# A four-row decoder layer: the order of calls in the first and the middle rows of every engine's program

**Profiler page.** One profiled execution on the slowest core, in us unless ns is written; L12 is line 12 of the kernel. 1 busy time (PEld: TensorE's weight loads), 2 busy tenths in 40 slices (PEclk: granted clock), 3 DMA queues, 4 the chain that ended last, 5 costly groups with the idle time before them and its releaser, 6 DMA issues.

```text
span 1623.6 us, 26011 instructions
## 1 busy us (share of the span) xinstructions
PE 1393.9 (86%) x6762; PEld 993.7 (61%) x6763; DVE 1108.8 (68%) x1549; ACT 936.9 (58%) x2422; POOL 493.5 (30%) x367
## 2 busy tenths in 40 slices
PE   1658998899999979999997999999853679999996
PEld 0336776554788745488873557876323557777774
DVE  2325668784978888487897758786876346666663
ACT  2445877435877833688783468777311346666652
POOL 0000001000002463100255210042442766666664
PEclk8679999999999999999998999999985789999998
DMA  7240798753268874336787425676932479999985
GB/s 270 105 145 28 197 302 205 200 138 102 59 158 228 185 201 114 106 89 160 215 207 187 102 87 128 161 190 149 233 87 93 98 156 247 237 237 230 247 189 68
DMA packets 137436, 265.44 MB, mean 163 GB/s; under 512 B 45945, under 2 KB 47434, under 8 KB 128513
## 3 DMA queue, kind: packets, MB, share of 16 engines
q0 software_dynamic: 36480, 126.75, 35.1%
q1 hardware_dynamic: 75120, 86.70, 18.2%
q10 hardware_dynamic: 25744, 50.87, 9.9%
HBM read 170.57 MB, written 46.21 MB: 134 GB/s over the span
## 4 chain that ended last, share of the span: by engine, by line
PE 42%; DMA 27%; DVE 12%; issue 10%; ACT 5%; POOL 2%; SPq 2%; POOLq 1%; DVEq 0%; ACTq 0%
DMA out<-y_ring,add_ids 14%; PE bank L671 10%; PE bank L694 7%; PE bank L654 5%; DMA y<-state 3%; DMA wout<-in_wout 3%; DMA y<-dbu 3%; PE pair L615 2%; PE pair L617 2%; PE pair L616 2%; DMA c_bc<-bc_dram 2%; PE bank L532 2%; PE pair L532 2%; DVE dbu L2033 1%; DVE state L2117 1%
## 5 line engine op out<-in xcount | busy, mean ns | idle before, releaser
L694 PE MATMUL bank<-wout,o_t 128*128 128x512 f32 x512 | 248.1, 641 | 23.5 <-DMA wout<-in_wout 19.2
L671 PE MATMUL bank<-v_aug,probs 128*128 128x129 f32 x2048 | 248.4, 276 | 7.6 <-ACT probs L1346 5.9
L671 PEld LDWEIGHTS bank<-v_aug,probs 128*128 128x128 f32 x2048 | 239.8, 192 | 23.9 <-ACT probs L1346 18.4
L2779 POOL DMA_INDIRECT lists<-entry,slot x128 | 205.1, 1603 | 100.3 <-DVE slot L2275 61.2
L1346 ACT ACTIVATE probs<-bank 128x512 f32<-128x512 f32 x256 | 152.9, 608 | 86.0 <-PE bank L654 40.0
L694 PEld LDWEIGHTS bank<-wout,o_t 128*128 128x128 f32 x512 | 103.8, 207 | 155.5 <-issue 155.1
L1355 ACT ACTIVATE decay<-delta,neg_a 128x511 f32<-128x511 f32 x256 | 165.1, 729 | 30.7 <-DVE state L2112 16.0
L2794 POOL DMA_DIRECT2D y<-dbu x32 | 29.0, 907 | 414.4 <-DVE dbu L2117 276.2
L2890 POOL DMA_INDIRECT out<-y_ring,add_ids x68 | 125.1, 1840 | 92.2 <-DMA out<-y_ring,add_ids 71.1
L2112 DVE TENSOR_TENSOR_SCAN state<-decay,state 128x1024 f32<-128x1024 f32 x64 | 144.8, 2280 | 4.9 <-ACT decay L1355 4.2
L2112 DVE TENSOR_TENSOR_SCAN dbu<-decay,dbu 128x1024 f32<-128x1024 f32 x64 | 144.3, 2279 | 5.1 <-ACT decay L1355 3.6
(11 more groups left out here) (242 smaller groups left out, 2846.1 us busy)
## 6 DMA issues: line engine op xcount, KB each, us to landing
y<-dbu POOLq DMA_DIRECT2D x32, 1024.0 KB, 9.9
wq<-wq_dram POOLq DMA_DIRECT2D x30, 1024.0 KB, 9.8
y<-state POOLq DMA_DIRECT2D x28, 1024.0 KB, 10.4
w_raw<-in_w_exp ACTq DMA_DIRECT2D x32, 768.0 KB
wout<-in_wout SPq DMA_DIRECT2D x64, 256.0 KB, 5.4
b_bc<-bc_dram SPq DMA_DIRECT2D x64, 256.0 KB, 4.4
c_bc<-bc_dram SPq DMA_DIRECT2D x64, 256.0 KB, 5.3
w_raw<-in_w_exp ACTq DMA_DIRECT2D x32, 512.0 KB
```

The lines of the kernel that those rows point to most:

```text
L671: mm = pe.matmul(bank_o[half][:, (t % 2) * (DH + 1):(t % 2 + 1) * (DH + 1)], probs[:, k, t * P:(t + 1) * P], v_aug[:, k, :], start=(k == 0 ...
L694: mm = pe.matmul((bank_o + bank_s)[t][:], o_t[:, h, t * P:(t + 1) * P], wout[:, h % 4, :], start=(h == 0), stop=(h == H - 1))
L2779: pool.indirect_dma_start(out=lists, out_offset=bass.IndirectOffsetOnAxis(ap=slot[:, t, k:k + 1].bitcast(U32), axis=0), in_=entry[:, t, :] ...
```

**Old kernel.**

- median of 3 runs: 1625.5 us (1621.89 to 1635.25)
- profiled execution: time / span: 1625.38 us / 1623.6 us
- TensorE busy: 1393.9 us (86%)
- VectorE busy: 1108.8 us (68%)
- ScalarE busy: 936.9 us (58%)
- GpSimd busy: 493.5 us (30%)
- mean granted TensorE clock: 0.933 of full speed
- DMA moved: 265.44 MB

**Reference program.**

```python
x = x + attn(layernorm(x), g_norm, Wq, Wkv, Wout, g_out)     # 16 heads of 128, one shared key and value head
x = x + ssm(ctx, layernorm(x), in_proj_w, conv_w, ...)       # state scan, 512 channels, 16 states, 512 steps
x = x + moe(layernorm(x), gate_weight, gate_up, down, alpha) # 32 experts, top 8, inner width 192
...
q = l2norm(q * 16) * 4;  k = l2norm(k) * 4;  out = softmax(q k^T) v;  out = layernorm(out @ Wout) * g_out
...
xc = causal_conv4(in_proj_w @ ctx);  u = silu(xc + conv_b)
dt, B, C = x_proj_w @ u;  delta = softplus(dt_proj_w @ dt + dt_proj_b);  A = -exp(A_log)
state = state * exp(delta * A) + (delta * u) * B;  y = sum_n(state * C) + D * u;  y = y * silu(z)
```

**Patch.** In `first_row` and `row(b, r)` of every engine's program calls are listed in another order. No call is added or left out, no function that is called changes, and `last_row` and all behind it stay. The lists are long; the diff is cut to the parts that the prediction speaks of, and one stretch of each other list.

```diff
@@ SyncE, row(b, r)
                 load_bc(b, 10)
+                load_bc(b, 11)
                 next_first(r)
-                load_bc(b, 11)
-                next_ctx(r)
                 load_bc(b, 12)
                 load_wout(b, 4)
+                load_wout(b, 6)
                 load_bc(b, 13)
+                next_ctx(r)
                 load_wout(b, 5)
-                load_wout(b, 8)
-                load_wout(b, 6)
-                load_wout(b, 9)
                 load_bc(b, 14)
                 load_wout(b, 7)
+                load_wout(b, 8)
+                load_wout(b, 9)
                 load_bc(b, 15)
...
@@ TensorE, first_row
                 scan_in(0, 2)
+                scan_in(0, 3)
                 norm_tr(0, 0)
-                scan_in(0, 3)
                 norm_tr(0, 1)
+                scan_params(0)
                 norm_tr(0, 2)
-                scan_params(0)
                 norm_tr(0, 3)
                 step_size(0, 0)
...
@@ TensorE, row(b, r)
                 out_proj(b, 3)
+                head_tr(b, 15)
                 norm_tr(r, 0)
                 out_proj(b, 4)
+                out_proj(b, 5)
                 norm_tr(r, 1)
                 norm_tr(r, 2)
-                out_proj(b, 5)
+                out_proj(b, 6)
                 norm_tr(r, 3)
-                head_tr(b, 15)
-                out_proj(b, 6)
-                q_piece(r, 0, 0)
+                out_proj(b, 7)
                 keys_values(r, 0)
                 keys_values(r, 1)
                 keys_values(r, 2)
                 keys_values(r, 3)
+                q_piece(r, 0, 0)
                 q_piece(r, 0, 1)
-                out_proj(b, 7)
                 out_proj(b, 8)
+                out_proj(b, 9)
                 scan_in(r, 0)
...
@@ ScalarE, first_row
                 neg_rates()
+                first_seed(0)
                 scan_pad(0, 0)
+                scan_pad(0, 1)
+                scan_pad(0, 2)
                 split_wkv()
+                scan_pad(0, 3)
+                scan_u(0)
+                norm_hi(0, 0)
+                norm_hi(0, 1)
                 split_wq(SPLIT_ORDER[0])
-                split_wq(SPLIT_ORDER[1])
-                scan_pad(0, 1)
-                first_seed(0)
-                scan_pad(0, 2)
-                norm_hi(0, 0)
-                split_wq(SPLIT_ORDER[2])
-                scan_pad(0, 3)
-                norm_hi(0, 1)
-                scan_u(0)
-                scan_rows(0)
                 norm_hi(0, 2)
                 norm_hi(0, 3)
+                scan_rows(0)
+                split_wq(SPLIT_ORDER[1])
                 step_parts(0, 0)
                 step_parts(0, 1)
-                split_wq(SPLIT_ORDER[3])
+                split_wq(SPLIT_ORDER[2])
                 step_parts(0, 2)
                 step_parts(0, 3)
                 value_copy(0, 0)
+                step_exp(0)
+                step_log(0)
                 key_squares(0)
+                value_copy(0, 1)
                 squares(0, 0, 0)
                 squares(0, 0, 1)
-                step_exp(0)
                 q_seed(0, "q0")
-                step_log(0)
                 q_scaled(0, 0, 0)
-                value_copy(0, 1)
                 q_scaled(0, 0, 1)
+                split_wq(SPLIT_ORDER[3])
+                key_copies(0)
...
@@ VectorE, first_row
-                split_wq(SPLIT_ORDER[0])
                 first_stats(0, 0)
...
                 convolution(0, 0)
+                convolution(0, 1)
                 first_norm(0, 2)
-                split_wq(SPLIT_ORDER[1])
                 first_norm(0, 3)
-                split_wkv()
                 norm_lo(0, 0)
                 norm_lo(0, 1)
-                split_wq(SPLIT_ORDER[2])
-                convolution(0, 1)
+                split_wkv()
+                split_wq(SPLIT_ORDER[0])
                 norm_lo(0, 2)
                 norm_lo(0, 3)
-                softplus(0)
+                split_wq(SPLIT_ORDER[1])
+                split_wq(SPLIT_ORDER[2])
                 q_norm(0, "k")
                 q_norm(0, "q0")
                 keys(0, 0)
+                keys(0, 1)
+                split_wq(SPLIT_ORDER[3])
+                q_norm(0, "q1")
+                softplus(0)
+                key_lo(0)
                 softplus_rest(0)
-                split_wq(SPLIT_ORDER[3])
-                keys(0, 1)
-                key_lo(0)
-                q_norm(0, "q1")
+                wq_stored(dve)
+                skip(0)
+                q_lows(0, 0, 2)
+                denominators(0, 0, 0)
                 softplus_log(0)
-                denominators(0, 0, 0)
                 denominators(0, 0, 1)
-                denominators(0, 1, 0)
-                q_lows(0, 0, 2)
                 softplus_sum(0)
                 scan_du(0)
-                wq_stored(dve)
-                skip(0)
...
@@ VectorE, row(b, r)
                 state_input(b, 15)
-                keys(r, 0)
-                keys(r, 1)
+                state_scan(b, 15, 0)
                 q_norm(r, "q0")
-                state_scan(b, 15, 0)
                 state_scan(b, 15, 1)
                 state_product(b, 15)
+                keys(r, 0)
                 last_sum(b)
                 conv_start(r)
                 convolution(r, 0)
+                keys(r, 1)
                 convolution(r, 1)
...
@@ GpSimd, row(b, r)
                 send_some(b - 1, 0, 3)
                 add_state(b, 5)
+                send_some(b - 1, 3, 6)
+                send_some(b - 1, 6, 9)
                 add_state(b, 6)
-                send_some(b - 1, 3, 6)
+                send_some(b - 1, 9, 12)
                 add_state(b, 7)
-                send_some(b - 1, 6, 9)
-                send_some(b - 1, 9, 12)
+                load_wq(r, 0)
                 add_state(b, 8)
```

More of the change, by code:

```diff
@@ L434, in row @@
                 load_bc(r, 0)
+                load_bc(r, 2)
+                load_wout(r, 3)
+                store_x2(b)
                 load_wout(r, 0)
-                load_bc(r, 2)
                 load_bc(r, 3)
                 load_bc(r, 4)
-                store_x2(b)
+                load_wout(r, 1)
                 load_bc(r, 5)
+                store_xf(b)
+                load_wout(r, 2)
                 next_x(r)
[L442 to L445, removed]
                 load_bc(r, 6)
@@ L780, in first_row @@
                 values(0, 0, 0)
+                values(0, 0, 1)
                 scores(0, 1, 1)
-                q_tr(0, 0, 2)
-                values(0, 0, 1)
                 scores(0, 1, 2)
-                head_tr(0, 0)
                 scores(0, 1, 3)
                 q_tr(0, 0, 3)
+                scores(0, 2, 0)
+                head_tr(0, 0)
                 values(0, 1, 0)
-                scores(0, 2, 0)
                 scores(0, 2, 1)
                 values(0, 1, 1)
+                q_piece(0, 1, 0)
                 scores(0, 2, 2)
-                q_piece(0, 1, 0)
                 scores(0, 2, 3)
                 q_piece(0, 1, 1)
+                scores(0, 3, 0)
                 values(0, 2, 0)
-                scores(0, 3, 0)
+                scores(0, 3, 1)
                 values(0, 2, 1)
                 q_piece(0, 1, 2)
-                scores(0, 3, 1)
                 scores(0, 3, 2)
@@ L810, in first_row @@
                 scores(0, 4, 0)
-                q_tr(0, 1, 2)
                 scores(0, 4, 1)
                 scores(0, 4, 2)
-                q_tr(0, 1, 3)
+                q_tr(0, 1, 2)
                 scores(0, 4, 3)
                 scores(0, 5, 0)
+                q_tr(0, 1, 3)
                 values(0, 4, 0)
+                head_tr(0, 3)
+                scores(0, 5, 1)
                 values(0, 4, 1)
-                scores(0, 5, 1)
                 q_piece(0, 2, 0)
                 scores(0, 5, 2)
-                head_tr(0, 3)
                 scores(0, 5, 3)
                 q_piece(0, 2, 1)
+                scores(0, 6, 0)
+                values(0, 5, 0)
                 head_tr(0, 4)
-                values(0, 5, 0)
-                scores(0, 6, 0)
                 scores(0, 6, 1)
@@ L831, in first_row @@
                 scores(0, 6, 2)
+                head_tr(0, 5)
                 scores(0, 6, 3)
+                scores(0, 7, 0)
                 q_piece(0, 2, 3)
-                scores(0, 7, 0)
                 values(0, 6, 0)
-                head_tr(0, 5)
                 values(0, 6, 1)
@@ L878, in row @@
                 scores(b, 11, 3)
+                values(b, 11, 0)
+                values(b, 11, 1)
+                q_tr(b, 3, 0)
                 head_tr(b, 10)
-                values(b, 11, 0)
-                q_tr(b, 3, 0)
-                values(b, 11, 1)
                 q_tr(b, 3, 1)
@@ L892, in row @@
                 scores(b, 13, 1)
+                scores(b, 13, 2)
                 head_tr(b, 11)
-                scores(b, 13, 2)
                 scores(b, 13, 3)
+                scores(b, 14, 0)
```

(176 more changed lines are left out.)

235 lines of the change are left out of this document (111 added, 124 removed).

**Predicted.** TensorE was taken as close to saturated except in the opening and the hand-over between rows. 1625.5 us, minus 20 for the opening, plus 3 for the middle rows, gave about 1608 us, range 1588 to 1638.

**Effect.** Change in run time: -3.8%.

With the change the kernel takes 1561.7 us (median of 4 runs, 1560.04 to 1568.8), beside 1623.7 us for the kernel before (4 runs, 1620.17 to 1635.25). The ratio is 0.9616, 95% interval 0.9567 to 0.9664: some 62 us less. The prediction of 1608 us had the side right and the size wrong.

The account below looks back on a forecast made before the run.

Parts of the forecast that it names:

- The opening: First row's start: statistics, convolution and silu first; scan's parameters at about 37 us, first query piece about 60; 20 us won.
- The stretch from there to the first scores: First row: key norm no longer behind the Ln, but last split and its store still gate VectorE; nothing added.
- of the 20 us won, I carry 20: First row up to the first scores: the 20 us won in the opening are carried, with nothing more for the key norm.
- TensorE carries it to the end: After the opening: the rest of a row is close to saturated, so a start won should carry to the end, 20 us.
- close to saturated: TensorE in the rest of a row, outside the opening and the hand-over between rows: nearly filled; no size given.
- The middle rows: Three rows, same work in slightly other order, only opening or closing hand-over waits; charged 1 us a row, 3 us slower.
- The rival of 1645 us: Middle rows lose some 10 us each in three rows, opening gives only 10; chance of slower by over 1% 0.19.

Follow-up runs that it names:

- the two halves alone: Two runs against the kernel before: only the lists of first_row new, 1579.6 us, ratio 0.9739; only the lists of row(b, r) new, 1612.5 us, ratio 0.9918.

**Why the prediction was right in direction and wrong in size.**

The main cause: in the first row's opening, calls that nothing soon needed stood ahead of calls that everything waited for, in lists that each engine works through in order, and TensorE, nearly saturated afterwards, could not make up for a late start. With the new order up to the first scores alone the kernel took 1577.8 us in place of 1623.4, 46 of the 62 us.

**The opening: right, sized a little low.** The prediction said that three query-weight splits on VectorE held back the second half of the convolution, and took 20 us for putting statistics, convolution and silu first, with the scan's parameters at about 37 us. They came at 33.2, and with that part alone in the new order the kernel took 1598.6 us, 25 us less.

**The stretch from there to the first scores: the step that failed.** The prediction named the key norm standing behind ScalarE's Ln, and then gave it no price, with the argument that the last split and its store would still gate VectorE ("of the 20 us won, I carry 20"). They didn't: in the kernel after, VectorE's first call behind the wait for the stores idles 0.2 us for them. Nor had they in the kernel before, where that call starts at 141.47 us right behind another, with no idle time ahead of it.

```profile
73.99 1.68 DVE L2088 TENSOR_SCALAR y<-state,d_skip 128x512 f32<-128x512 f32 x4 [0.20 <-DMA wq_dram<-o_t]
```

The last split waits only on ScalarE's copy and on its place in the list, so it moved up with the rest, from 101 us to 64, and its store with it. So the term put at nothing was the second largest of all: with this stretch in the new order as well, the kernel took 1577.8 us in place of 1598.6, 21 us less. Of these, about 10 are the softplus: VectorE reached it early and idled for the Ln, 30.0 us in the kernel before, while the key norm's inputs had been ready at 90.3 us and had to wait until 97.8.

```profile
94.66 1.89 ACT L1309 ACTIVATE du<-decay 128x2048 f32<-128x2048 f32 x1
...
96.58 1.23 DVE L2068 TENSOR_SCALAR dbu<-decay 128x2048 f32<-128x2048 f32 x1 [29.98 <-ACT du L1309]
97.84 0.16 DVE L1956 SCALAR_TENSOR_TENSOR rs_t<-rs_x,rs_yy 128x4 f32<-128x4 f32 x1
```

TensorE stood behind them at the third query piece (the kernel before; in the kernel after that wait is gone):

```profile
99.80 0.76 PE L615 MATMUL pair<-wq,xn_hi 128*128 128x512 f32 x1 [10.86 <-ACT q_s L1325]
```

With the opening new and, on top of it, only the softplus behind the norms and its exponential and Ln earlier on ScalarE, the kernel took 1588.8 us. The Trainium skill, page "PSUM — Partial Sum Buffer", section "Engine vs sequencer instructions", says that VectorE's queue is strictly first in, first out. By that rule a call that waits holds up every call behind it, ready or not. The trace agrees: the key norm starts right behind the softplus, 7.5 us after its input.

Another part is TensorE's own order, at which the prediction did not look at all. It had alternated each step size with a key projection. With only TensorE's list new on top of the opening, the kernel took 1591.6 us, 7 us less, but within the spread of the runs. What the traces show of it is smaller: from the first step size to the first query piece TensorE idled 1.45 us in the old order and nothing in the new one; the rest of what that stretch varies by follows the granted clock, from 0.55 to 0.83, also between executions with the same calls. How the remaining us of the 21 divide stays open.

**"TensorE carries it to the end": right.** With only the first row new, the 44.7 us that row 1's scan parameters had gained were 45.5 in row 2 and 45.7 in row 3, and 44 us in the total. Row 0 was even shorter behind its first scores, 251.8 us in place of 257.1, with the scan's first input also earlier, 93.6 us in place of 143.3. There the prediction's "close to saturated" was too strong: from 120 to 160 us TensorE had been busy 32.5 of 40 us.

**The middle rows: the wrong sign.** The prediction charged 3 us for them, on the ground that an output projection moved ahead of the keys and behind its weight load. With only the lists of the middle rows new the kernel took 1612.5 us, 11 us less. It had priced the wait that might open and not the one that could close, though the kernel before shows the latter: TensorE waited some 5 us in each hand-over, 16.1 us in all, for the normalised x of the next row. With the middle rows alone in the new order that wait is gone, and other waits of TensorE grew by some us. Which of the moved calls closed it is read from the lists and not shown by a run.

**The last row, whose lists did not change: not forecast.** Between row 3's scan parameters and the last gate logits the kernel after is 6.6 us shorter (293.7 us in place of 300.3). In the output projections there the waits for weights are 6.2 us in place of 8.2, and one stretch of 18 us ran at a granted clock of 0.81 before and none of the same stretch below 1.00 after. No run isolates this part, and in the two halves alone the same distance was 295.4 and 297.7 us.

**The rival of 1645 us** (the old order's waits in the middle rows eat the gain) has nothing in its favour: from one row's scan parameters to the next it was 277.3 and 273.6 us in place of 279.8 and 277.9.

**What to carry to other kernels.**

In hand-ordered lists, look at each wait of an in-order engine for what stands ready behind it, not for who released it: here a 30 us idle of VectorE, cheap by its own share, sat in front of the norm that the first scores needed. When one engine is nearly saturated later, every us of its late start counts in full, so follow the start up to that engine's first steady work and price each stretch on the way, not just the first. And price the waits that a new order closes with the same care as those that it may open. When two executions are set against each other by landmarks, look first at a landmark ahead of the first moved call: here up to 3.6 us of a lead were already there.

**What the runs showed of the hardware.**

TensorE's late start went together with a low clock. The kernel before, in windows of 20 us (columns as in the windows ahead; the clock is the third number from the end):

```profile
40.00:60.00 20.00, 7.13 (x19) 3.38 (x20) 12.73 (x16) 9.04 (x10) 0.00 (x0) 0.67 0.52 210
60.00:80.00 20.00, 17.80 (x54) 9.69 (x52) 1.41 (x2) 7.33 (x10) 0.00 (x0) 0.67 0.01 3
80.00:100.00 20.00, 7.69 (x38) 6.23 (x38) 3.32 (x7) 11.02 (x43) 0.00 (x0) 0.84 0.00 1
100.00:120.00 20.00, 13.69 (x41) 9.35 (x42) 6.87 (x7) 8.83 (x37) 1.48 (x2) 0.67 0.74 260
```

And the kernel after:

```profile
40.00:60.00 20.00, 16.95 (x80) 12.81 (x80) 5.90 (x6) 17.91 (x48) 0.00 (x0) 0.91 0.76 299
60.00:80.00 20.00, 14.32 (x50) 9.32 (x50) 10.04 (x16) 13.72 (x46) 1.60 (x2) 0.83 0.51 180
80.00:100.00 20.00, 20.00 (x118) 16.09 (x117) 16.09 (x12) 10.76 (x29) 0.00 (x0) 1.00 0.39 135
```

A clock of 0.67 is the mean of a window in which TensorE stood for two thirds of the time at 1.2 GHz and for one at 2.4 GHz. From 60 to 80 us the engine was busy 17.8 of 20 us and still had 0.67: it did work at the low level, behind a stretch in which it was busy 7.1 of 20 us. A matmul of the key projections took 410 ns there, 280 ns at the full clock. The Trainium skill, "TensorE: Matmul & The Clock Gate", Part 1, says that the low clock is the default and that activity releases it. The traces agree at the two ends: 0.67 from 40 to 60 us before, busy 7.1 of 20 us, and 1.00 from 80 to 100 us after, busy throughout. They don't agree everywhere: with the opening and TensorE's order new, TensorE was busy all of 40 to 60 us and was granted 0.66, so here being busy was not enough.

```profile
40.00:60.00 20.00, 20.00 (x74) 14.70 (x75) 4.58 (x2) 11.60 (x23) 0.00 (x0) 0.66 0.72 280
```

Order and clock can be told apart in one stretch, from TensorE's first step size to its first query piece, which holds the same matmuls in all kernels (the clock as the mean over the stretch):

| kernel | order of step sizes and key projections | us | TensorE idle, us | granted clock |
|---|---|---|---|---|
| before | old | 15.1 | 1.45 | 0.67 |
| only the middle rows new | old | 16.2 | 1.44 | 0.57 |
| only the opening new | old | 16.3 | 1.45 | 0.56 |
| opening, softplus late | old | 13.6 | 1.44 | 0.75 |
| opening, TensorE's order | new | 14.2 | 0 | 0.55 |
| only the first row new | new | 13.1 | 0 | 0.61 |
| opening and on to the first scores | new | 9.9 | 0 | 0.83 |
| after | new | 9.9 | 0 | 0.83 |

The windows of the two executions that run the same calls up to there, the opening alone and the opening with the softplus late:

```profile
41.95:58.26 16.31, 14.86 (x45) 8.88 (x45) 4.58 (x2) 8.14 (x11) 0.00 (x0) 0.56 0.82 321
```

```profile
41.05:54.64 13.59, 12.15 (x44) 7.74 (x45) 4.58 (x2) 8.14 (x11) 0.00 (x0) 0.75 0.77 300
```

The same calls took 13.6 or 16.3 us in the old order and 9.9 or 13.1 us in the new one (the kernel after and the one with only the first row new), by the clock of the execution. The order itself took away the 1.45 us of idle time. So most of the difference between 16.3 us with the opening alone and 9.9 us with the order up to the first scores is the clock's, and it does not come with the new order every time. What part of the 21 us of the medians is the clock's isn't told apart.
